# One level of Strassen's scheme for the sum over edges of a graph layer

### Which function is being tuned?

```python
h = jnp.maximum(_layernorm(x, axis=-1), 0.0)
mask = (adj > 0).astype(x.dtype)
deg = jnp.sum(mask, axis=1, keepdims=True)
agg = mask @ h / jnp.maximum(deg, 1.0)
self_f = h @ W_self + b_self
nb_f = agg @ W_nb + b_nb
combined = jnp.concatenate([self_f, nb_f], axis=-1)
out = combined @ W_comb + b_comb
x = x + jax.nn.relu(out)
```

### What does the change do?

Rows, inner dimension and columns of the sum are each halved: a row block of 256 nodes is two halves of 128, the inner dimension is paired tile by tile, and the 256 features are two halves of 128. Seven products of combinations replace the eight products of halves. The combinations of z are made once in the first stage (by GpSimd, then split into high and low float16). The combinations of mask blocks are differences of two blocks, made from their bytes: VectorE's blocks hold byte 184, -1 as an 8-bit float, ScalarE's the byte of 1, and their exclusive or is 0 (of either sign) where both are set; for the operand of M1 the sign bits of one block are first taken off. Two of the four mask blocks of a step are formed on VectorE, two on ScalarE by a steep sigmoid. Degrees come from a column of ones in four of the seven operands. The own term no longer stays on chip: it is stored to the output in the first stage and read again. A step takes four blocks of 128 x 2048 edges, and a row block has two steps; the seven products of a step are 16 matmuls of 256 or 257 columns each, into seven banks of PSUM. After a row block's two steps ScalarE copies the low halves, VectorE merges the seven sums and finishes 256 nodes.

```diff
...
+            def load_block(i, b):
+                if i > 0:
+                    if b in (A22, A11):
+                        sp.wait_ge(formed_v, 2 * (i - 1) + 1 + (b == A11))
+                    else:
+                        sp.wait_ge(formed_s, 2 * (i - 1) + 1 + (b == A21))
+                sp.dma_start(stage[:, b, :], adj[i * 4 + b, :, :]).then_inc(stage_full[b], DONE)
+            def load_step(i):
+                for b in (A12, A21, A22, A11):
+                    load_block(i, b)
+            def store_own(j):
+                sp.wait_ge(own_ready, j + 1)
+                sp.dma_start(out[j, :, :], own[:, j % 2, :, :].rearrange("p t d -> p (t d)")).then_inc(own_stored[j % 2], DONE)
+            def load_again(r):
+                if r >= 2:
+                    sp.wait_ge(stored[r % 2], (r // 2) * DONE)
+                sp.dma_start(x_again[:, r % 2, :], x[r, :, :]).then_inc(again_full[r % 2], DONE)
+                sp.dma_start(own[:, r % 2, :, :].rearrange("p t d -> p (t d)"), out[r, :, :]).then_inc(again_full[r % 2], DONE)
...
+            def combine(j):
+                c = combos[:, j % 2, :, :]
+                z = c[:, 0:4, :].rearrange("p (t f) m -> p t f m", t=2)
+                pool.wait_ge(z_copied, j + 1)
+                pool.tensor_tensor(c[:, 4:6, :], z[:, 0, :, :], z[:, 1, :, :], ALU.add)
+                pool.tensor_tensor(c[:, 6:8, :], z[:, :, 0, :], z[:, :, 1, :], ALU.add)
+                pool.tensor_tensor(c[:, 8, :], c[:, 3, :], c[:, 0, :], ALU.subtract).then_inc(combined, 1)
+            def set_ones(first, end):
+                for n, value in ONES_OF.items():
+                    pool.memset(t16[:, first:end, n, D:D + 1], value).then_inc(ones_set, 1)
...
+            def high_of_t(j):
+                act.wait_ge(z_copied, j + 1)
+                act.activation(t16[:, j, M2:M2 + 2, 0:P], combos[:, j % 2, 0:4:3, :], ACT.Copy).then_inc(t_high, 1)
+                if j == PAIRS - LATE:
+                    act.wait_ge(ones_set, 2 * len(ONES_OF))
+                act.wait_ge(combined, j + 1)
+                act.activation(t16[:, j, M4:M4 + 5, 0:P], combos[:, j % 2, 4:9, :], ACT.Copy).then_inc(t_high, 1)
+            def form(i, b):
+                act.wait_ge(stage_full[b], (i + 1) * DONE)
+                if i >= 1:
+                    act.wait_ge(turned_s, 2 * (i - 1) + 1 + (b == A21))
+                act.activation(mask[:, b, :].bitcast(FP8), stage[:, b, :], ACT.Sigmoid, bias=steep, scale=STEEP,
+                               saturate=False).then_inc(formed_s, 1)
...
+            def form_both(i):
+                form(i, A12)
+                form(i, A21)
+            def copy_low_a(r):
+                act.wait_ge(product_done, 7 * (2 * r + 1) + 4)
+                if r >= 1:
+                    act.wait_ge(own_added, 2 * r)
+                act.activation(prod_a, banks[:, M2:M2 + 4, P:D + 1], ACT.Copy).then_inc(low_copied, 1)
+            def copy_low_b(r):
+                act.wait_ge(product_done, 7 * (2 * r + 2))
+                act.activation(prod_b, banks[:, M6:M6 + 3, P:D], ACT.Copy).then_inc(low_copied, 1)
...
+            def product(r, h, n):
+                i = 2 * r + h
+                if n in (M4, M3):
+                    pe.wait_ge(turned_v, 2 * i + 1 + (n == M3))
+                else:
+                    pe.wait_ge(operand_ready, 3 * i + {M5: 1, M6: 1, M2: 2, M7: 2, M1: 3}[n])
+                if h == 0:
+                    if r > 0:
+                        if n in (M4, M3, M5, M2):
+                            pe.wait_ge(merged_a, r)
+                        else:
+                            pe.wait_ge(merged_b, r)
+                    elif n in (M5, M2):
+                        pe.wait_ge(own_ready, PAIRS - 2)
+                    elif n in (M6, M7):
+                        pe.wait_ge(own_ready, PAIRS - 1)
+                    elif n == M1:
+                        pe.wait_ge(own_ready, PAIRS)
+                if i == 0 and n == M4:
+                    pe.wait_ge(t_low, 2 * KQ)
+                    pe.wait_ge(ones_set, 2 * len(ONES_OF))
+                if i == 1 and n == M4:
+                    pe.wait_ge(t_low, 2 * PAIRS)
+                width = D + 1 if n in ONES_OF else D
+                bytes_of = operands[:, i % 2, OPERAND[n], :].bitcast(FP8).rearrange("p (c m s) -> p c m s", c=4, s=SUB)
+                for c in range(4):
+                    for s in range(SUB):
+                        mm = pe.matmul(banks[:, n, 0:width], bytes_of[:, c, :, s], t16[:, KQ * h + SUB * c + s, n, 0:width],
+                                       start=(h == 0 and c == 0 and s == 0), stop=(h == 1 and c == 3 and s == SUB - 1))
+                mm.then_inc(product_done, 1)
+            for r in range(PAIRS):
+                for h in range(HALVES_OF_K):
+                    for n in ORDER:
+                        product(r, h, n)
...
+            def own_of(j):
+                dve.wait_ge(z_copied, j + 1)
+                if j == 0:
+                    dve.wait_ge(c_ready, 1)
+                if j >= 2:
+                    dve.wait_ge(own_stored[j % 2], (j // 2) * DONE)
+                dve.scalar_tensor_tensor(own[:, j % 2, :, :], pair_ps[j % RING][:, :, 0:D], SELF_SCALE,
+                                         c_row[:, :].rearrange("p (o d) -> p o d", o=1).to_broadcast([P, 2, D]),
+                                         ALU.mult, ALU.add).then_inc(own_ready, 1)
+            def low_of_t(j):
+                dve.wait_ge(t_high, 2 * j + 1)
+                dve.tensor_tensor(t16[:, j, M2:M2 + 2, P:D], combos[:, j % 2, 0:4:3, :], t16[:, j, M2:M2 + 2, 0:P],
+                                  ALU.subtract).then_inc(t_low, 1)
+                dve.wait_ge(t_high, 2 * j + 2)
+                dve.tensor_tensor(t16[:, j, M4:M4 + 5, P:D], combos[:, j % 2, 4:9, :], t16[:, j, M4:M4 + 5, 0:P],
+                                  ALU.subtract).then_inc(t_low, 1)
...
+            def form(i, b):
+                dve.wait_ge(stage_full[b], (i + 1) * DONE)
+                dve.tensor_scalar(mask[:, b, :], stage[:, b, :], 0.0, float(MINUS_ONE_BYTE),
+                                  ALU.is_gt, ALU.mult).then_inc(formed_v, 1)
+            def turn_own(i, b):
+                n = M4 if b == A22 else M3
+                dve.wait_ge(formed_v, 2 * i + 1 + (b == A11))
+                if i >= 2:
+                    dve.wait_ge(product_done, 7 * (i - 2) + ORDER.index(n) + 1)
+                dve.transpose(operands[:, i % 2, OPERAND[n], :], mask[:, b, :].bitcast(U32)).then_inc(turned_v, 1)
+            def turn_other(i, b):
+                dve.wait_ge(formed_s, 2 * i + 1 + (b == A21))
+                dve.transpose(turned[:, b - A12, :], mask[:, b, :].bitcast(U32)).then_inc(turned_s, 1)
+            def differences(i):
+                slot = operands[:, i % 2, :, :]
+                a11, a22 = slot[:, O3, :], slot[:, O4, :]
+                def twice(a):
+                    return a.rearrange("p (o w) -> p o w", o=1).to_broadcast([P, 2, SPAN // 4])
+                if i >= 2:
+                    dve.wait_ge(product_done, 7 * (i - 1))
+                dve.wait_ge(turned_v, 2 * (i + 1))
+                dve.wait_ge(turned_s, 2 * (i + 1))
+                dve.tensor_tensor(slot[:, O5:O5 + 2, :], turned[:, :, :], twice(a11), ALU.bitwise_xor
+                                  ).then_inc(operand_ready, 1)
+                dve.tensor_tensor(slot[:, O7:O7 + 2, :], turned[:, :, :], twice(a22), ALU.bitwise_xor
+                                  ).then_inc(operand_ready, 1)
+                dve.scalar_tensor_tensor(slot[:, O1, :], a22, SIGN_OFF, a11, ALU.bitwise_and, ALU.bitwise_xor
+                                         ).then_inc(operand_ready, 1)
+            def make_first(i):
+                form(i, A22)
+                form(i, A11)
+            def make_second(i):
+                turn_own(i, A22)
+                turn_own(i, A11)
+            def make_third(i):
+                turn_other(i, A12)
+                turn_other(i, A21)
+                differences(i)
+            def merge_a(r):
+                dve.wait_ge(low_copied, 2 * r + 1)
+                dve.tensor_tensor(prod_a[:, :, 0:P], banks[:, M2:M2 + 4, 0:P], prod_a[:, :, 0:P], ALU.add).then_inc(merged_a, 1)
+                dve.tensor_tensor(deg.rearrange("p (n o) -> p n o", o=1), prod_a[:, 0:2, P:P + 1], prod_a[:, 2:4, P:P + 1],
+                                  ALU.add).then_inc(deg_summed, 1)
+                dve.wait_ge(deg_summed, r + 1)
+                dve.tensor_scalar(deg_held, deg, Z_HELD, None, ALU.max).then_inc(deg_clamped, 1)
+                dve.wait_ge(deg_clamped, r + 1)
+                dve.reciprocal(rdeg, deg_held).then_inc(rdeg_ready, 1)
+            def merge_b(r):
+                dve.wait_ge(low_copied, 2 * r + 2)
+                dve.tensor_tensor(prod_b, banks[:, M6:M6 + 3, 0:P], prod_b, ALU.add).then_inc(merged_b, 1)
+            def finish(r):
```

(127 more changed lines are left out.)

347 lines of the change are left out of this document (129 added, 218 removed).

### What did one profiled run look like?

How to read it: one execution, slowest core, us unless ns; L and a number is a source line. 1 busy time by engine, 2 the same in 40 slices (tenths; PEclk the granted TensorE clock), 3 DMA queues, 4 the chain that set the end, 5 groups by cost and what they waited for, 6 DMA issues and landing times.

```text
span 1000.0 us, 14269 instructions
## 1 busy us (share of the span) xinstructions
PE 989.9 (99%) x4696; PEld 460.5 (46%) x4696; DVE 673.9 (67%) x1163; ACT 585.0 (59%) x675; POOL 30.5 (3%) x73
## 2 busy tenths in 40 slices
PE   7999999999999999999999999999999999999998
PEld 4555444444444444444444444444444444444443
DVE  6886677986776666766667666676666766667711
ACT  5888886775655556655556555565555655556500
POOL 2332000000000000000000000000000000000000
PEclk9999999999999999999999999999999999999999
DMA  9621399999888898888988888888888888888600
GB/s 344 251 85 43 140 421 371 416 420 377 320 316 321 312 341 317 319 322 312 342 312 322 322 313 336 318 322 322 312 328 328 323 315 321 321 326 326 218 16 10
DMA packets 58994, 295.04 MB, mean 295 GB/s; under 512 B 6624, under 2 KB 24160, under 8 KB 26208
## 3 DMA queue, kind: packets, MB, share of 16 engines
q1 hardware_dynamic: 58976, 294.81, 78.6%
HBM read 286.39 MB, written 8.39 MB: 295 GB/s over the span
## 4 chain that ended last, share of the span: by engine, by line
PE 98%; DMA 1%; DVE 0%; SPq 0%; issue 0%
PE pair_ps L360 89%; PE pair_ps L351 8%; PE turn_ps L333 1%; DMA self_f<-in_x_dram 1%; PE pair_ps L381 0%; DVE x_again L439 0%; SPq L195 0%; SPq L193 0%; DVE z L505 0%; DVE fold L502 0%; DVE x_again L442 0%; DVE part L485 0%; DVE part L482 0%; DVE x_again L488 0%; SPq L177 0%
## 5 line engine op out<-in xcount | busy, mean ns | idle before, releaser
L360 PE MATMUL pair_ps<-z,mask_t 128*128 128x512 f16 x4096 | 885.8, 379 | 0.0
L290 ACT ACTIVATE mask<-mask 128x2048 uint8<-128x2048 uint8 x256 | 488.0, 1908 | 341.4 <-DVE mask_t L430 341.4
L360 PEld LDWEIGHTS pair_ps<-z,mask_t 128*128 128x128 fp8e4 x4096 | 396.2, 98 | 475.7
L430 DVE STREAM_TRANSPOSE mask_t<-mask 128x512 uint32<-128x512 uint32 x256 | 181.7, 710 | 219.8 <-PE pair_ps L360 214.3
L424 DVE TENSOR_SCALAR mask<-stage 128x2048 uint8<-128x2048 int32 x256 | 308.1, 1203 | 6.0 <-DMA stage<-in_adj_dram 5.9
L351 PE MATMUL pair_ps<-mask_t 128*128 128x512 f16 x384 | 87.8, 379 | 0.0
L351 PEld LDWEIGHTS pair_ps<-mask_t 128*128 128x128 f16 x384 | 37.6, 98 | 38.6
L290 ACT ACTIVATION_READ_ACCUMULATOR mask<-mask 128x1 f32 x256 | 48.1, 188 | 0.0
L482 DVE SCALAR_TENSOR_TENSOR part<-pair_ps,rdeg,self_f 128x256 f32<-128x256 f32 x64 | 31.0, 484 | 15.7 <-DVE rdeg L477 11.9
L269 ACT ACTIVATE self_f<-self_f,x_again 128x256 f32<-128x256 f32 x64 | 35.0, 605 | 8.7 <-POOL x_again L260 8.7
L447 DVE SCALAR_TENSOR_TENSOR mask_t<-turn_ps,mask_t 128x512 f16<-128x512 f32 x32 | 21.8, 681 | 19.3 <-ACT mask_t L276 19.3
(11 more groups left out here) (31 smaller groups left out, 93.0 us busy)
## 6 DMA issues: line engine op xcount, KB each, us to landing
stage<-in_adj_dram SPq DMA_DIRECT2D x256, 1024.0 KB, 5.9
self_f<-in_x_dram SPq DMA_DIRECT2D x16, 512.0 KB, 15.4
x_again<-in_x_dram SPq DMA_DIRECT2D x64, 128.0 KB, 5.3
out_dram<-x_again SPq DMA_DIRECT2D x64, 128.0 KB, 5.1
z<-in_L_gnn_W_comb_dram SPq DMA_DIRECT2D x2, 256.0 KB, 4.8
z<-in_L_gnn_W_self_dram SPq DMA_DIRECT2D x1, 256.0 KB, 3.6
z<-in_L_gnn_W_nb_dram SPq DMA_DIRECT2D x1, 256.0 KB, 4.5
z<-in_L_gnn_b_comb_dram SPq DMA_DIRECT2D x1, 128.0 KB, 6.4
```

The source lines that it names most:

```text
L290: act.activation(mask[:, a, :], mask[:, a, :], ACT.Copy, accum_out=deg_part[:, n, a:a + 1]).then_inc(counted, 1)
L360: mm = pe.matmul(acc[n], bytes_of[:, :, s], z16[:, SUB * e + s, :], start=(e == 0 and s == 0), stop=(e == CHUNKS - 1 and s == SUB - 1))
L430: dve.transpose(mask_t[:, n, :, a, :], src).then_inc(transposed, 1)
```

### What were the times without the change?

| | before |
|---|---|
| time, median of 3 | 1003.81 us (1001.38 to 1004.27) |
| profiled execution | 1001.76 us, span 1000.0 us |
| TensorE matmul busy | 989.9 us (99%) |
| TensorE weight load busy | 460.5 us (46%) |
| VectorE busy | 673.9 us (67%) |
| ScalarE busy | 585.0 us (59%) |
| DMA | 295.04 MB, 78.6% of 16 engines |
| chain that ended last | TensorE 98% |

### What was expected?

The prediction took TensorE's matmuls to bound the sum, with VectorE pacing the first stage. First stage 137, sum 790 and tail 12 make 939 us, plus 3 outside the span: 942 us, range 905 to 990.

### What happened to the run time?

The kernel now needs 2.9% less time.

The changed kernel takes 973.99 us (median of 4, 973.66 to 974.36) against 1003.24 us (1001.38 to 1004.27): a ratio of 0.9711, 95% interval 0.9694 to 0.9727. It is 29 us faster, where 61 were forecast. The profiled execution took 974.36 us, its span is 972.6 us.

The account below looks back on a forecast made before the run.

Parts of the forecast that it names:

- TensorE sets the pace of the sum: Sum over edges: 7168 matmuls of 256 or 257 columns on TensorE, 767 us streaming, 790 us with starts and waits.
- the 3 ns that the prediction had added: Sum: about 3 ns added to each matmul for starts and waits, as in the kernel before.
- A weight load of 98 ns still just fits: Sum on TensorE: one weight load of 98 ns for every 107 ns of columns, still hidden behind its matmul.
- The prediction's way to a slower kernel: Sum: a third of each 98 ns load shows, 139 ns a matmul, 996 us, time 1148 us; chance of slower 0.11.
- VectorE needs about 21 us for a row block of the sum: Sum: VectorE's forms, transposes, exclusive-ors and merge take about 21 of 24.7 us per output block, close but not the bound.
- The DMA is the tightest of the rest: Sum: DMA must move about 9.2 MB per output block, 373 GB/s, against 393 seen at a share of 96.4%.
- The first stage takes 137 us: Stage before the sum: grows from about 110 us to 137, VectorE needing about 3.7 us for a pair of tiles.
- The tail grows to about 12 us: After the last matmul: about 12 us, as seven products must be merged.
- the time outside the span: Outside the profiled span: 3 us added to the 939 us sum of terms.

### Why was the prediction wrong, and which step of it?

The main cause of the outcome is an order on GpSimd in the first stage. The change puts the new combinations of z on GpSimd behind the shift for the norm of a later pair. That closes a ring through VectorE's statistics, GpSimd's shift, GpSimd's combinations, ScalarE's copy and VectorE's subtraction, 9.83 us for every two pairs of tiles. With nothing changed but the combinations put before the shift, the kernel took 944.4 us and not 974.0: 29.6 us. VectorE's wait for the copy went from 36.2 us to 0.2 with it. With the loads of edges spread over the stage instead, that wait stayed and 4.7 us were gained.

Point by point:

- TensorE sets the pace of the sum, 7168 matmuls in 790 us: right. It took 790 us, 109.8 ns a matmul where nothing waits. Before, a matmul of 512 columns took 216.3 ns, so 255.4 more columns take 106.5 ns more, 2.4 a nanosecond; at that rate both kernels spend about 2.9 ns on a matmul beyond its columns, the 3 ns that the prediction had added. The Trainium skill's page "TensorE: Matmul & The Clock Gate", section "Back-to-back issue gap", gives columns over 2.4 plus 2.5 ns for a single gap; by that rule it would be an estimated 109.4 ns, and this trace agrees for a whole stream. The same section of the Trainium skill says that in a stream the rule over-counts at 512 columns, with about 131 ns measured; here a stream of 512 columns ran at 216.3 ns, so the rule holds and that figure does not.
- A weight load of 98 ns still just fits behind 107 ns of columns: right, and with more room than the listed 98 ns told. With matmuls cut to 128 columns, weight loads came 60 ns apart at full clock. The prediction's way to a slower kernel, a third of each load showing (1148 us), was not there.
- VectorE needs about 21 us for a row block of the sum, close but not the bound: right. It was busy for 81% of 24.6 us, 20 us.
- The DMA is the tightest of the rest, behind TensorE: right. With half the matmuls left out, the DMA was full at 404 GB/s, and a row block would need 22.7 us against TensorE's 24.6.
- The first stage takes 137 us, by VectorE's 3.7 us for a pair of tiles: this step failed. The sum effectively started at 174.9 us, 38 late. VectorE's work was about as priced (73% of 4.9 us is 3.6), but the stage was priced by the work of its busiest engine, and its pace, 4.9 us a pair, came from a ring of waits over three engines with no engine full. The order on GpSimd could be read in the changed kernel: the call of the shift stands above that of the combination, and the shift waits for statistics that VectorE makes at the end of its turn. GpSimd's operations were not priced at all.
- The tail grows to about 12 us: it is 7.3 us; and the time outside the span was 1.8 us, not 3.

The terms add up: 38 us too little for the stage, 5 too much for the tail and 1 outside the span make the 32 us between the forecast 942.0 and the measured 974.0. With the ring opened the kernel took 944.4 us, 2 us from the forecast, but so close only by luck: the stage was then still 7 us longer than forecast, and the tail and the time outside the span 6 us shorter.

What stays of the stage's excess: with the ring opened, the sum effectively starts at 144.1 us, 7 later than forecast. Part of it is GpSimd's new work beside VectorE's: leaving out GpSimd's combinations gave another 7.4 us, most likely because the two lengthen each other, though no run parts that from the work itself. Part is x tiles behind edges: issuing x two pairs earlier gave 3.4 us. The wait at the seam, 8.7 us for the first differences, was not to be had by the orders tried: moved away, it came back as waits for a merge and for edges. Parts of these gains overlap, and how they divide was not settled.

### What carries over to other kernels?

Price a stage not only by the work of each engine but by its rings: write down for each engine the order of one turn, and follow a wait from engine to engine until it returns; the sum along the way is a lower limit on the turn even if no engine is full. When a new operation goes to an engine with time to spare, ask what it queues behind, and put the operation that others wait for before the one that itself waits. When a wait at a seam is taken away, look for the next one: here 8.7 us at the first differences became 7.9 at the first merge.

### What did the runs show of the hardware?

- VectorE's subtraction of two operands in SBUF, 128 x 640, took 0.82 us where no sum of GpSimd ran beside it and 1.35 us where one did; GpSimd's sum of 128 columns took 0.45 us, and 1.03 us beside that subtraction. The Trainium skill's page "SBUF — State Buffer", section "Who interferes with whom", says that a VectorE instruction with two inputs in SBUF contends with a GpSimd instruction that reads SBUF; the trace agrees, and both sides were seen to grow.
- A weight load listed at 98 ns lets the next one follow after 60 ns: with one matmul in 16 of 256 or 257 columns and the others of 128, 137 weight loads took 8.19 us at a granted clock of 1.00.
- TensorE's granted clock was 1.00 in the sum from 190 to 950 us, with twice as many weight loads in a microsecond as before (9.1 against 4.7). It was 0.91, a mean of its two levels of 2.4 and 1.2 GHz, from 60 to 160 us of the changed kernel, where TensorE was busy for 72%; from 30 to 110 us of the kernel before, where it was busy without a gap, it had been 1.00. Behind the wait of 8.7 us at the seam it was 0.50 for 3.6 us. In the run with half the matmuls, with TensorE waiting in each row block, it was 0.80 on the mean.
